# Maxima of neighbours: the second tile's one-hot pick made by ScalarE in slots that serve two tiles

### Which function is being tuned?

```python
x = _layernorm(x + _L0_gnn_ref(x, adj, L0_gnn_W, L0_gnn_attn_src, L0_gnn_attn_dst), axis=-1)
x = _layernorm(x + _L1_gnn_ref(x, adj), axis=-1)
x = _layernorm(x + _L2_gnn_ref(adj, x, L2_gnn_attn), axis=-1)
x = _layernorm(x + _L3_gnn_ref(x, L3_gnn_W, L3_gnn_a, adj, 8192), axis=-1)
...
def step(carry, a):                      # in _L1_gnn_ref: a is 128 rows of adj
    mask = a != 0
    masked = jnp.where(mask[:, :, None], x[None, :, :], neg)
    m = jnp.max(masked, axis=1)
    has_nbr = jnp.any(mask, axis=1)
    out = jnp.where(has_nbr[:, None], m, jnp.zeros((), x.dtype))
    return (carry, out)
```

### Which lines change?

In slots that serve both tiles, VectorE now makes only the first tile's one-hot matrix. ScalarE makes the second tile's in two passes over 128x1024: `off` = |rank - order|, then `other` = relu(1 - 2 off), which is 1 where the rank is equal and 0 elsewhere. `other` is a ring of six slots, and a new semaphore, `second`, counts both passes, with two added for each slot that has no pick of ScalarE. TensorE waits for it in two-tile slots. ScalarE's loop is rewritten to go over chunks and pairs like the other engines: in each pair it makes two of the four rank copies before its picks and two after them.

```diff
--- before.py
+++ after.py
@@ -750,6 +750,7 @@
         ROWS = 3
         LAG = IDLE
         HALVES = CW // SUB
+        AHEAD = 6
         LOOK = 2
         NI = NPR // RING
         prew = sb("prew", [P, P], F32)
@@ -761,13 +762,15 @@
         order = sb("order", [P, RING, 2, CW], BF16)
         parts = sb("parts", [P, 3, T, P], BF16)
         hot = sb("hot", [P, 2, RING, CW], BF16)
+        off = sb("off", [P, 2, CW], BF16)
+        other = sb("other", [P, AHEAD, CW], BF16)
         zero = sb("zero", [P, SUB], BF16)
         count = ps("count", [P, 2, SUB], F32)
         rowv = ps("rowv", [P, ROWS, HALVES, SUB], F32)
         (loaded, parts_in, pre_ok, best_ok, count_ready, order_ready, pair_begun, pair_done, hot_ready, row_ready, row_used,
-         best_done, best_st) = (sem(n) for n in ("loaded", "parts_in", "pre_ok", "best_ok", "count_ready", "order_ready",
+         best_done, best_st, second) = (sem(n) for n in ("loaded", "parts_in", "pre_ok", "best_ok", "count_ready", "order_ready",
                                                  "pair_begun", "pair_done", "hot_ready", "row_ready", "row_used", "best_done",
-                                                 "best_st"))
+                                                 "best_st", "second"))
         mask_in = [sem(f"mask_in{r}") for r in range(RING)]
         blk = block()
 
@@ -814,14 +817,19 @@
 
             def products(s, pair, sides):
                 pe.wait_ge(hot_ready, s + 1)
+                if len(sides) == 2:
+                    pe.wait_ge(second, s * 2 + 2)
                 pe.wait_ge(row_used, s + IDLE + 1)
                 for h in range(HALVES):
+                    cols_ = slice(h * SUB, (h + 1) * SUB)
                     for side in sides:
+                        one = (other[:, bass.ds(s % AHEAD, 1), cols_] if side == 1 and len(sides) == 2
+                               else hot[:, side, bass.ds(s % RING, 1), cols_])
                         for part in range(3):
                             last = nc.tensor.matmul(
                                 rowv[:, bass.ds(s % ROWS, 1), h].rearrange("p a c -> p (a c)"),
                                 parts[:, part, pair * 2 + side],
-                                hot[:, side, bass.ds(s % RING, 1), h * SUB:(h + 1) * SUB].rearrange("p a c -> p (a c)"),
+                                one.rearrange("p a c -> p (a c)"),
                                 start=side == sides[0] and part == 0, stop=side == sides[-1] and part == 2)
                 last.then_inc(row_ready, 1)
 
@@ -862,16 +870,51 @@
 
         @blk.scalar
         def _(act):
+            def ranks(q, r, some):
+
+                for n in some:
+                    b, h = divmod(n, HALVES)
+                    act.wait_ge(count_ready, q * 2 * HALVES + n + 1)
+                    nc.scalar.activation(order[:, r, b, h * SUB:(h + 1) * SUB], count[:, n % 2], ACT.Identity,
+                                         bias=turn[:, 2 * P + 2:], scale=-1.0 / NEG).then_inc(order_ready, 1)
+
+            def pick(s, k, rank):
+
+                nc.scalar.activation(off[:, bass.ds(s % 2, 1)].rearrange("p a c -> p (a c)"), order[:, k, 1], ACT.Abs,
+                                     bias=turn[:, bass.ds(rank & (2 * P - 1), 1)], scale=-1.0).then_inc(second, 1)
+                act.wait_ge(row_used, s + ROWS + LAG + LAG + 1 - AHEAD)
+                act.wait_ge(second, s * 2 + 1)
+                nc.scalar.activation(other[:, bass.ds(s % AHEAD, 1)].rearrange("p a c -> p (a c)"),
+                                     off[:, bass.ds(s % 2, 1)].rearrange("p a c -> p (a c)"), ACT.Relu, bias=1.0,
+                                     scale=-2.0).then_inc(second, 1)
+
             act.sem_inc(order_ready, 2)
             act.wait_ge(loaded, 48)
-            for q in range(NQ1 + LOOK):
-                if q >= RING:
-                    act.wait_ge(pair_done, q - RING + 1)
-                for n in range(2 * HALVES):
-                    b, h = divmod(n, HALVES)
-                    act.wait_ge(count_ready, q * 2 * HALVES + n + 1)
-                    nc.scalar.activation(order[:, q % RING, b, h * SUB:(h + 1) * SUB], count[:, n % 2], ACT.Identity,
-                                         bias=turn[:, 2 * P + 2:], scale=-1.0 / NEG).then_inc(order_ready, 1)
+            for q in range(LOOK):
+                ranks(q, q, range(2 * HALVES))
+            with act.Fori(0, NC) as ch:
+                act.sem_inc(second, 2 * IDLE)
+                low = base_of(act, ch * NPR)
+                word = word_of(act, ch * NPR)
+                for pair in range(NPR):
+                    k = pair % RING
+                    r = (pair + LOOK) % RING
+                    q = ch * NPR + pair
+                    edge = edges(low, word)
+                    act.wait_ge(pair_done, q + 1)
+                    ranks(q + LOOK, r, (0, 1))
+                    if pair + 1 < NPR:
+                        word = word_of(act, q + 1)
+                    act.wait_ge(order_ready, q * 2 * HALVES + 2 * HALVES + 2)
+                    with act.Fori(edge[0], edge[1]) as s:
+                        act.sem_inc(second, 2)
+                    with act.Fori(edge[1], edge[2]) as s:
+                        pick(s, k, edge[3] - 1 - s)
+                    act.wait_ge(second, edge[2] * 2)
+                    with act.Fori(edge[2], edge[3]) as s:
+                        act.sem_inc(second, 2)
+                    ranks(q + LOOK, r, (2, 3))
+                    low = edge[3]
 
         @blk.vector
         def _(dve):
@@ -881,6 +924,7 @@
             nc.vector.memset(best[:], 0.0).then_inc(best_ok, 1)
             dve.wait_ge(best_ok, 1)
             dve.sem_inc(row_used, ROWS + LAG)
+            dve.sem_inc(pair_done, RING - LOOK)
 
             def pick(s, k, side, rank):
 
@@ -910,8 +954,7 @@
                         pick(s, k, 0, s - edge[0]).then_inc(hot_ready, 1)
                         take(s, ch)
                     with dve.Fori(edge[1], edge[2]) as s:
-                        pick(s, k, 0, s - edge[0])
-                        pick(s, k, 1, edge[3] - 1 - s).then_inc(hot_ready, 1)
+                        pick(s, k, 0, s - edge[0]).then_inc(hot_ready, 1)
                         take(s, ch)
                     if pair + 1 < NPR:
                         word = word_of(dve, q + 1)
```

### What did one profiled run look like?

How to read it: one execution, slowest core, us unless ns; L and a number is a source line. 1 busy time by engine, 2 the same in 40 slices (tenths; PEclk the granted TensorE clock), 3 DMA queues, 4 the chain that set the end, 5 groups by cost and what they waited for, 6 DMA issues and landing times. The chain is left out here.

```text
span 11005.3 us, 304562 instructions
## 1 busy us (share of the span) xinstructions
PE 9486.8 (86%) x112903; PEld 7077.0 (64%) x112904; DVE 9644.3 (88%) x10951; ACT 5151.6 (47%) x4385; POOL 3.6 (0%) x7
## 2 busy tenths in 40 slices
PE   2999999998099999999999999929999838888883
PEld 1999999998044444444444444429999828888883
DVE  5988888888688888888988888879999779999996
ACT  3666666653011111111111111129999828888883
POOL 0000000000000000000000000000000000000000
PEclk6999999999599999999999999969999959999996
DMA  9999999974311111111111111133333337777774
GB/s 322 279 276 274 275 272 273 276 202 119 125 34 32 33 33 33 33 33 33 33 33 33 34 34 32 32 128 102 100 101 100 99 109 152 153 153 152 152 153 115
DMA packets 1947290, 1364.61 MB, mean 124 GB/s; under 512 B 1671090, under 2 KB 1804722, under 8 KB 1911732
## 3 DMA queue, kind: packets, MB, share of 16 engines
q1 hardware_dynamic: 1919924, 1332.95, 47.3%
q10 hardware_dynamic: 26752, 23.54, 0.7%
HBM read 748.00 MB, written 204.47 MB: 87 GB/s over the span
## 5 line engine op out<-in xcount | busy, mean ns | idle before, releaser
L821 PE MATMUL p_rowv<-p_hot,p_parts 128*128 x16920 | 3811.8, 380 | 133.7 <-issue 72.4
L821 PEld LDWEIGHTS p_rowv<-p_hot,p_parts 128*128 128x128 bf16 x16920 | 1601.5, 98 | 2280.7 <-issue 499.3
L896 DVE TENSOR_TENSOR p_best<-p_rowv,p_best x2050 | 2507.0, 1223 | 312.2 <-PE p_rowv L821 266.5
L873 ACT ACTIVATE p_order<-p_count,p_turn 128x512 bf16<-128x512 f32 x1032 | 681.1, 686 | 3584.4 <-PE p_count L812 3584.2
L536 PE MATMUL p_s_acc<-p_s_rhs,p_s_m 128*128 128x66 bf16 x49152 | 2155.7, 193 | 2.7 <-issue 2.5
L500 DVE SCALAR_TENSOR_TENSOR p_s_m<-p_s_negs,p_s_d,p_s_mask 128x1024 bf16<-128x1024 f32 x1536 | 1881.9, 1280 | 220.7 <-PE p_s_acc L536 213.6
L1275 PE MATMUL p_acc<-p_vals,p_wT 128*128 128x128 f32 x16384 | 2040.9, 279 | 0.5 <-ACT p_wT L1224 0.5
L1275 PEld LDWEIGHTS p_acc<-p_vals,p_wT 128*128 128x128 f32 x16384 | 1952.5, 195 | 1.5 <-ACT p_wT L1224 0.8
L536 PEld LDWEIGHTS p_s_acc<-p_s_rhs,p_s_m 128*128 128x128 bf16 x49152 | 1884.2, 97 | 3.2 <-issue 3.2
L887 DVE TENSOR_SCALAR p_hot<-p_order,p_turn 128x1024 bf16 x2820 | 1312.2, 480 | 220.4 <-issue 192.3
L531 PE MATMUL p_s_acc<-p_s_rhs,p_s_mask 128*128 128x132 bf16 x12288 | 1409.5, 222 | 0.0
(11 more groups left out here) (209 smaller groups left out, 4045.7 us busy)
## 6 DMA issues: line engine op xcount, KB each, us to landing
p_neg<-negn SPq DMA_DIRECT2D x512, 512.0 KB, 4.0
p_s_raw<-in_adj SPq DMA_DIRECT2D x220, 1024.0 KB, 5.2
negn<-p_s_neg SPq DMA_DIRECT2D x220, 512.0 KB, 4.1
p_s_rhs<-rhs SPq DMA_DIRECT2D x512, 214.0 KB, 3.2
p_o_raw<-in_adj SPq DMA_DIRECT2D x36, 1024.0 KB, 9.8
negn<-p_o_neg SPq DMA_DIRECT2D x36, 512.0 KB, 7.4
p_s_negs<-rows SPq DMA_DIRECT2D x8, 2048.0 KB, 11.2
rhs<-p_o_r SPq DMA_DIRECT2D x4, 3168.0 KB, 11.5
```

The source lines that it names most:

```text
L821: last = nc.tensor.matmul(rowv[:, bass.ds(s % ROWS, 1), h].rearrange("p a c -> p (a c)"), parts[:, part, pair * 2 + side], hot[:, side, ba ...
L896: nc.vector.tensor_tensor(cols_, rowv[:, bass.ds((s + ROWS - LAG) % ROWS, 1)].rearrange("p a h c -> p (a h c)"), cols_, ALU.max).then_inc( ...
```

### What were the times without the change?

| | before |
|---|---|
| median of 3 runs | 11012.48 us (11010.44 to 11016.58) |
| profiled execution: time / span | 11007.09 / 11005.3 us |
| PE (TensorE matmul) busy | 9486.8 us, 86% |
| DVE (VectorE) busy | 9644.3 us, 88% |
| ACT (ScalarE) busy | 5151.6 us, 47% |
| products L821 | 16920 matmuls |
| takes L896 / picks L887 | 2050 / 2820 |

### What happened to the run time?

Run time went up by 4.3%.

| | before | after |
|---|---|---|
| median | 11012.93 us | 11483.92 us (11476.02 to 11486.21) |
| ratio, 95% interval | | 1.0429 [1.0414, 1.0443] |
| span of the profiled execution | 11005.3 us | 11479.9 us |
| PE busy / DVE busy / ACT busy | 9486.8 / 9644.3 / 5151.6 us | 9585.8 / 9307.7 / 6829.2 us |

The kernel became 471 us slower. The first lines are from the page of the kernel after, its groups by cost (busy us, mean ns of one | idle us just before them and what ended most of it); the two lines of L829 answer to the products in the earlier trace rows, L940 to the takes and L931 to the picks.

The account below looks back on a forecast made before the run. The prediction took TensorE as nearly the bound in two-tile slots, VectorE as setting the pace in one-tile slots. Stall 166 less gain 77 gave +89 us on 11012, less a little for lead: 11090 us, range 10960 to 11270.

Parts of the forecast that it names:

- The second pick would come late, and the kernel be slower: At each pair's two-tile slots: ScalarE's chain starts late, first pick ready about 4129.9 against 4129.42; slower had chance 0.62.
- a stall put at 166: TensorE's wait for ScalarE's first pick in a pair: mean 0.65 us, 166 us over 256 pairs.
- what the forecast took off for lead: Whole kernel: a little less than the +89 us sum, for lead that a stall gives back.
- Some 0.3 us for loops: ScalarE, between a pair's rank copies and its first pass: loops were to take some 0.3 us.
- The price of the passes: ScalarE, each two-tile slot: two passes over 1024 columns at 1.15 us each, 2.3 us a slot, under TensorE's 2.64.
- The stall by leading slots: TensorE before a pair's two-tile slots: about 2.2 us with one leading one-tile slot, 0.5 with two, none with three or more.
- The gain of 77 us: Runs of two-tile slots: earlier first pick and more lead after short runs, 0.3 us a pair, 77 us.

### Why was the prediction wrong in size and right in direction?

The main cause: the second tile's pick stands at the end of a chain that ScalarE can start only once TensorE has entered the pair, so TensorE waits for it before the first slot for both tiles in most pairs, 1.65 us in the mean against 0.23 us before. 1.42 us in 256 pairs are 364 us; over the whole stage TensorE's idle time rose by 372 us. TensorE's granted clock was also lower, the more so the longer it waited in the runs here: 246 us of the stage at 1.2 GHz instead of 48. Half of the 198 us more is 99 us, and TensorE's busy time rose by 99.0 us. Together that is the 471 us measured. That it is the late start is shown: with the picks put ahead of the rank copies (and two of TensorE's counts moved behind the slots for both tiles), and all their work kept, the kernel took 10988.47 us, 0.997 of the kernel before; with all of ScalarE's new work kept but TensorE not waiting for it, it took 11019.81 us, the time of before. The move of the counts wasn't run alone. But with the counts in their place, too, the time lost went with TensorE's wait: 1.65 us and 471 us after the change, 0.92 us and 199 us with a loop moved, 0.65 us and 114 us with one of ScalarE's two passes left out, 0.22 us and nothing where TensorE didn't wait for ScalarE.

- **The second pick would come late, and the kernel be slower.** Right. It was forecast at +78 us (11012 to 11090) and came out at +471, far above the range, which ended at 11270. Of the 393 us between them 206 are TensorE's wait (372 us more idle time, against a stall put at 166), 99 are the clock, 77 a gain that was counted on and didn't come, and 11 what the forecast took off for lead.
- **"Some 0.3 us for loops".** This is the step that failed: the time between ScalarE's rank copies and its first pass. There its sequencer loads the next pair's word, checks that this pair's ranks are there, and goes through one iteration of a loop for each leading slot (a slot for the first tile alone), in which it only adds 2 to a semaphore. That took 0.96, 1.37, 1.79 and 2.22 us for one, two, three and four leading slots, 1.57 us in the mean: about 0.5 us and 0.43 us for each iteration. With that loop moved behind the picks the gap was 0.59 us and the kernel 262 us faster. The Trainium skill, Advanced Engine Details and Errata, "Control Flow Timing", has about 108 ns for a compare-and-branch; by the 0.43 us here that is an estimated quarter of an iteration. No run here shows a branch alone, and what the rest goes to wasn't measured.
- **The price of the passes.** Forecast at 2.3 us for the two that make one pick; they took 1.15 + 0.17 + 1.06 = 2.38 us, so that the nearest row, a pass of the same width elsewhere in the kernel, was a good guide. The Trainium skill, ScalarE: Activation LUTs, "Rules for kernel authors", gives about 0.3 us for an instruction and 0.83 ns an element, by which 1024 columns would be an estimated 1.15 us; the trace has 1.14 and 1.06. Their pace of 2.3 us a slot is also under TensorE's 2.6 us, and inside a run of slots for both tiles TensorE doesn't pause (no idle time in any run between 3400 and 6200 us), as forecast.
- **What lies behind the last pass was left out.** TensorE starts 0.43 us after the second pass ends, as a median. This belongs to the chain, once a pair.
- **The stall by leading slots.** TensorE's wait was put at 2.2 us with one leading slot, 0.5 with two and none with three or more, 0.65 us in the mean. It was 2.86, 2.04, 1.27 and 0.16 us for one to four. With two leading slots TensorE reached the place 3.8 us after the pair began, as forecast (3.9), while the pick was ready to use after 5.84 us instead of 4.4 (medians). Because most pairs have two or three leading slots, an error of about 1.5 us in the chain went nearly whole into the mean.
- **The clock.** The sum had no term for it. TensorE's granted clock was at half for 246 us of the stage, with one of ScalarE's two passes left out for 79 us, with the loop moved for 113, with the picks first for 41. The Trainium skill, TensorE: Matmul & The Clock Gate, "HAM oscillation — how this bites in real kernels", prices time at the low clock at half of it; the trace agrees, with 99.0 us more of busy time for 198 us more at half.
- **The gain of 77 us.** It was put at 0.3 us a pair, and kept small because VectorE waits for TensorE in the very slots that are relieved. That reason was right. With the picks put ahead of the rank copies, 335 us less of picks come with 263 us more of waiting in VectorE, and the kernel gains only 34 us; 77 us was about twice too much. TensorE's idle time in the whole stage was 170.4 us before the change, which bounds what VectorE's time could give back.
- **What a shorter chain gives back.** With the second of the two passes left out (so that the picks are not one-hot), 1.23 us of the chain, TensorE's wait fell by 1.00 us a pair and the kernel's time to 11136.0 us, a quarter of the loss still there.

### What carries over to other kernels?

When an engine takes over a piece of work, ask first what stands ahead of it in that engine's program and what that waits for: its start counts, more than its pace, and here the order of ScalarE's picks and rank copies, with two of TensorE's counts moved to suit, was worth 495 us (11483.92 against 10988.47). Count the sequencer's instructions as well, above all loops that run once per item and only move a semaphore: they show as idle time that ends with "issue". And before moving work off an engine look whether that engine waits in just the stretch that is relieved; then little can be had, however much work is moved.

### What did the hardware show that was not expected?

A loop on ScalarE with nothing in it but one addition to a semaphore took 0.43 us an iteration. TensorE started 0.43 us after the end of the ScalarE pass that it waited for, in the median. And TensorE's granted clock followed the waits, though TensorE was busy for most of each pair. With 1.65 us of idle time before the first slot for both tiles, in the mean of the pairs, it was at 1.2 GHz in 63 stretches of the stage (246 us); with 0.92 us, where the loop was moved, in 28 (113 us); with 0.65 us, where one pass was left out, in 14 (79 us); and with 0.23 us, before the change, in 7 (48 us). Those 7 lie at the ends of chunks, about 520 us apart. Of the 63 nearly all begin right behind an idle time of 2.0 to 4.3 us.
